# Moving weight additions, a stripe, a fill of ones and the first block loads in a graph network kernel

## The diff under test

Each of the last 34 pauses holds one weight addition instead of two; two more stand behind the last window, and 288 instead of 280 are issued ahead of the experts, so that 252 instead of 212 run beside layer 1. The ones of the matching's operands are written by ScalarE instead of VectorE. GpSimd's stripe (the source of the weight blocks' fill) is made behind its 25 gathers of x instead of ahead of them, and so is the mask `later`. The out-degree's first six windows are no longer made ahead of the matching but in it, and the spreading of layer 0's slice weights comes after the digits. In layer 1 the loads of the first two count blocks are issued ahead of those of its weights, and TensorE waits for the weights at their first use.

```diff
--- before.py
+++ after.py
@@ -41,7 +41,7 @@
 NT = 98
 PARTS = 4
 BLOCK_CELLS = 128 * N
-BEFORE_EXPERTS = 280
+BEFORE_EXPERTS = 288
 HEADS, GROUPS = 8, 64
 C4 = HEADS * GROUPS // 128
 DIGITS = 5
@@ -462,8 +462,9 @@
 
 
 FILLS = 2
-PAUSES, IN_PAUSE = 34, 2
+PAUSES, IN_PAUSE = 34, 1
 EARLY = PAUSES * IN_PAUSE
+BEHIND = 2
 ACT_FILLS = 6
 GATHERS = 2
 
@@ -490,6 +491,8 @@
     for k in range(IN_PAUSE):
         if w >= NW - PAUSES:
             add_weight(nc, g, pool, (w - (NW - PAUSES)) * IN_PAUSE + k)
+    if w == 0:
+        pool.wait_ge(e.striped, 1)
     for j in range(FILLS * w, min(FILLS * (w + 1), T)):
         pool.dma_start(g.weight_cells[j * 128:(j + 1) * 128, :],
                        e.stripe[:, e.middle - j * P:e.middle - j * P + N]).then_inc(g.weights_filled, 16)
@@ -502,10 +505,12 @@
     def _(pool):
         for w in range(NW):
             add_window(nc, g, pool, w, e)
+        for t in range(EARLY, EARLY + BEHIND):
+            add_weight(nc, g, pool, t)
         pool.wait_ge(g.counts_added, 16 * (EC + 1))
         g.heavy.fetch(pool)
 
-    add_weights(nc, g, EARLY, BEFORE_EXPERTS)
+    add_weights(nc, g, EARLY + BEHIND, BEFORE_EXPERTS)
 
 
 def load_edges(nc, g, tag, sp, raw, loads, loaded):
@@ -567,21 +572,21 @@
                 for j in range(ACT_FILLS, T):
                     pool.dma_start(g.count_cells[j * 128:(j + 1) * 128, :],
                                    e.marks[:, MIDDLE - j * P:MIDDLE - j * P + N]).then_inc(g.counts_filled_too, 16)
-                nc.gpsimd.memset(e.stripe[:, :], 0.0).then_inc(blank, 1)
-                pool.wait_ge(blank, 1)
-                pool.affine_select(out=e.stripe[:, MIDDLE:MIDDLE + P], in_=e.stripe[:, MIDDLE:MIDDLE + P],
-                                   compare_op=ALU.not_equal, fill=1.0, base=0, pattern=[[-1, P]],
-                                   channel_multiplier=1).then_inc(striped, 1)
-
-                nc.gpsimd.memset(e.later[:, :], 0.0).then_inc(blank, 1)
-                pool.wait_ge(blank, 2)
-                pool.affine_select(out=e.later[:, :], in_=e.later[:, :], compare_op=ALU.is_gt, fill=-2.0, base=0,
-                                   pattern=[[-1, 128]], channel_multiplier=1).then_inc(e.later_ready, 1)
                 pool.wait_ge(rows_known, 32)
                 for t in range(T):
                     pool.indirect_dma_start(out=g.XN[:, t, :], out_offset=None, in_=x_dram[:, :],
                                             in_offset=bass.IndirectOffsetOnAxis(ap=i_dst[:, t:t + 1], axis=0)
                                             ).then_inc(e.dst_gathered, 16)
+
+                nc.gpsimd.memset(e.later[:, :], 0.0).then_inc(blank, 1)
+                pool.wait_ge(blank, 1)
+                pool.affine_select(out=e.later[:, :], in_=e.later[:, :], compare_op=ALU.is_gt, fill=-2.0, base=0,
+                                   pattern=[[-1, 128]], channel_multiplier=1).then_inc(e.later_ready, 1)
+                nc.gpsimd.memset(e.stripe[:, :], 0.0).then_inc(blank, 1)
+                pool.wait_ge(blank, 2)
+                pool.affine_select(out=e.stripe[:, MIDDLE:MIDDLE + P], in_=e.stripe[:, MIDDLE:MIDDLE + P],
+                                   compare_op=ALU.not_equal, fill=1.0, base=0, pattern=[[-1, P]],
+                                   channel_multiplier=1).then_inc(striped, 1)
 
             @block.sync
             def _(sp):
@@ -604,6 +609,10 @@
                 for j in range(ACT_FILLS):
                     act.dma_start(g.count_cells[j * 128:(j + 1) * 128, :],
                                   e.marks[:, MIDDLE - j * P:MIDDLE - j * P + N]).then_inc(g.counts_filled, 16)
+                rows = 2 * DIGITS + 1
+                for side in e.side:
+                    for j in range(Earlier.RING):
+                        nc.scalar.copy(side[:, j, :], g.ones[0:rows, 0:1].broadcast_to([rows, WT * 128]))
 
             @block.tensor
             def _(pe):
@@ -613,8 +622,6 @@
                 last.then_inc(ids_turned, 1)
                 e.slices.multiply(pe)
                 e.out.open(pe)
-                for n in range(e.out.EARLY):
-                    e.out.add(pe, n)
 
             @block.vector
             def _(dve):
@@ -627,8 +634,6 @@
                 dve.drain()
                 nc.vector.memset(pad[:, EC + 1:ET], 1.0)
                 nc.vector.tensor_scalar(pad[:, EC:EC + 1], g.iota_p[:, :], float(EREST), None, ALU.is_ge)
-                for side in e.side:
-                    nc.vector.memset(side[:, :, :], 1.0)
                 nc.vector.memset(e.value[:, :, 0], 1.0)
                 dve.wait_ge(loaded, 96)
                 nc.vector.tensor_copy(fsrc[:, :], raw[:, 0, :])
@@ -661,8 +666,6 @@
                 nc.vector.tensor_tensor(g.cell_off[:, :], g.cell_off[:, :], pad[:, :], ALU.mult)
                 dve.drain()
                 nc.vector.tensor_tensor(g.cell_id[:, :], g.cell_off[:, :], g.trash[:, :], ALU.add).then_inc(ids_ready, 1)
-                e.slices.spread(dve)
-
                 dve.wait_ge(ids_turned, 1)
                 ids = pturn[0:NT].rearrange("p c n -> p (c n)")
                 x1, x2, x3, nh, nl = (digits[0:NT, r, :] for r in range(DIGITS))
@@ -694,6 +697,8 @@
                 nc.vector.tensor_scalar(nh, hi, 256.0, None, ALU.mult).then_inc(digits_made, 1)
                 nc.vector.scalar_tensor_tensor(out=nl, in0=hi, scalar=-256.0, in1=sq, op0=ALU.mult,
                                                op1=ALU.subtract).then_inc(digits_made, 1)
+                e.slices.spread(dve)
+                dve.drain()
                 for k in range(PARTS - 1):
                     of = weights[:, :] if k == 0 else rest[:, :]
                     nc.vector.tensor_copy(e.value[:, :, k + 1], of)
@@ -703,8 +708,6 @@
                         dve.drain()
                 e.slices.finish(dve)
                 e.out.start(dve)
-                for n in range(e.out.EARLY):
-                    e.out.hots(dve, n)
     return e
 
 
@@ -767,8 +770,6 @@
 
 class OutDegrees:
 
-
-    EARLY = 6
 
     def __init__(self, nc, g, sb, ps, sem):
         self.nc, self.g = nc, g
@@ -1106,8 +1107,7 @@
                         last = nc.vector.tensor_tensor(hots[:, n % 2, :, k, :], hots[:, n % 2, :, 0, :],
                                                        e.value[:, cols, k:k + 1].broadcast_to([128, U, T]), ALU.mult)
                     last.then_inc(hot_ready, 1)
-                    if e.out.EARLY + n < NW:
-                        e.out.hots(dve, e.out.EARLY + n)
+                    e.out.hots(dve, n)
                     if n >= 1:
                         same.close(dve, n - 1)
                     for norm in norms:
@@ -1148,8 +1148,7 @@
                                                     hots[:, n % 2, u].rearrange("p a t -> p (a t)"),
                                                     start=False, stop=False, skip_group_check=True)
                         last.then_inc(hot_used, 1)
-                        if e.out.EARLY + n < NW:
-                            e.out.add(pe, e.out.EARLY + n)
+                        e.out.add(pe, n)
                 e.out.close(pe)
                 nc.tensor.matmul(pdeg[0:P, 0:PARTS * T], nothing[:, 0:P], nothing[:, 0:PARTS * T], start=False,
                                  stop=True).then_inc(opened, 1)
@@ -1734,12 +1733,13 @@
 
         @block.sync
         def _(sp):
-            for out, name in ((w2, "W2"), (w3, "W3"), (w4, "W4")):
-                sp.dma_start(out[:, :], a["L1_gnn_" + name]).then_inc(w_loaded, 16)
-            for out, name in ((b1, "b1"), (b2, "b2"), (b3, "b3"), (b4, "b4")):
-                sp.dma_start(out[:, :], a["L1_gnn_" + name].partition_broadcast(128)).then_inc(w_loaded, 16)
             sp.wait_ge(cleared, 1)
             for j in range(T):
+                if j == 2:
+                    for out, name in ((w2, "W2"), (w3, "W3"), (w4, "W4")):
+                        sp.dma_start(out[:, :], a["L1_gnn_" + name]).then_inc(w_loaded, 16)
+                    for out, name in ((b1, "b1"), (b2, "b2"), (b3, "b3"), (b4, "b4")):
+                        sp.dma_start(out[:, :], a["L1_gnn_" + name].partition_broadcast(128)).then_inc(w_loaded, 16)
                 if j == RESIDENT + STREAMED - 1:
                     sort.load(sp, a)
                 if j >= RESIDENT + STREAMED:
@@ -1801,12 +1801,13 @@
             def multiply(p, j):
                 m = TURN[p] + j
                 out, w, rows = {0: (64, w2, 128), 2: (128, w3, 64), 3: (D, w4, 128)}[p]
+                if m == 0:
+                    pe.wait_ge(w_loaded, 16 * 7)
                 pe.wait_ge(turn_read, m + 1)
                 if m >= 2:
                     pe.wait_ge(made_read, m - 1)
                 nc.tensor.matmul(psL[0:P, m % 2, 0:out], uT[0:rows, m % 2, :], w[0:rows, :], start=True, stop=True).then_inc(made, 1)
 
-            pe.wait_ge(w_loaded, 16 * 7)
             pe.wait_ge(cleared, 1)
             for p in range(4):
                 if p == 1:
```

## The computation

```python
def gcn_conv(x, src, dst, W, b, n):              # layer 1, four times; layer 2 is alike, with edge weights
    h = x @ W
    deg = jnp.zeros((n,), h.dtype).at[dst].add(1.0)
    dinv = jax.lax.rsqrt(jnp.maximum(deg, 1e-12))
    norm = dinv[src] * dinv[dst]
    msg = h[src] * norm[:, None]
    return jax.ops.segment_sum(msg, dst, num_segments=n) + b
```

## Where the time went without the edit

| what | before |
| --- | --- |
| time, median of 3 | 4079.09 us |
| profiled execution | 4079.29 us, span 4077.5 us |
| busy: PE, DVE, ACT, POOL | 74%, 43%, 25%, 58% |
| mean granted TensorE clock | 0.861 |
| chain that ended last: PE, POOL, DVE, issue | 46%, 15%, 15%, 10% |
| POOL count additions, L483 | x391, 645.6 us busy, 155.3 us idle before |
| POOL weight additions, L1194 | x391, 633.5 us busy, 214.8 us idle before |
| fills with ones on VectorE, L631 | 2 of 3.47 us |

### Its profile

The page is one execution under the profiler, slowest core; times in us unless marked ns, Lnnn a source line. Parts: engine busy times, 40 slices in busy tenths (PEclk is TensorE's granted clock), DMA queues, the critical chain, the costliest instruction groups (busy, mean ns, idle before and its releaser), DMA issues.

```text
span 4077.5 us, 49188 instructions
## 1 busy us (share of the span) xinstructions
PE 3033.3 (74%) x16263; PEld 2191.1 (54%) x16264; DVE 1742.9 (43%) x4545; ACT 1012.4 (25%) x2147; POOL 2347.7 (58%) x1900
## 2 busy tenths in 40 slices
PE   4999976474487895798259999979997454455698
PEld 3555553353257655787148878865553233334465
DVE  6555535734376675110811212234443343444344
ACT  1666632202346541233301100012220000001121
POOL 5888888888776770677666556630002666663121
PEclk9999997677799995899579999989998576766799
DMA  6663232122456654787344443320215333335332
GB/s 248 177 193 70 5 38 1 0 18 2 116 142 167 150 119 118 198 213 211 52 106 142 142 131 125 128 79 31 71 58 169 90 94 91 96 91 137 102 122 76
DMA packets 284516, 440.11 MB, mean 108 GB/s; under 512 B 167039, under 2 KB 213523, under 8 KB 270565
## 3 DMA queue, kind: packets, MB, share of 16 engines
q1 hardware_dynamic: 118978, 285.09, 22.3%
q0 software_dynamic: 164448, 147.39, 19.2%
q10 hardware_dynamic: 864, 4.80, 0.3%
HBM read 318.97 MB, written 117.63 MB: 107 GB/s over the span
## 4 chain that ended last, share of the span: by engine, by line
PE 46%; POOL 15%; DVE 15%; issue 10%; DVEq 4%; another core or an unknown queue 4%; DMA 4%; ACT 2%; SPq 1%; ACTq 0%; POOLq 0%; PEldq 0%; PEld 0%
PE g_acc L2219 11%; POOL count_cells L483 9%; POOL weight_cells L1194 5%; PE f2m_pR L2900 4%; PE same_scores L1014 4%; PE g3g_pp L1255 3%; DVE X L1281 3%; PE f3e_pH L3230 3%; PE f2m_pR L2872 3%; PE f3e_pY L3239 3%; PE g_acc L1772 2%; PE same_scores L1018 2%; DMA weight_cells<-added_weight,added_row 1%; PE f1e_pY L2649 1%
## 5 line engine op out<-in xcount | busy, mean ns | idle before, releaser
L1194 POOL DMA_INDIRECT weight_cells<-added_weight,added_row x391 | 633.5, 1620 | 214.8 <-issue 116.3
L1242 POOL DMA_INDIRECT g3g_got<-relations,g3g_idx x416 | 401.3, 965 | 610.8 <-ACTq L101 424.0
L483 POOL DMA_INDIRECT count_cells<-cells_count,added_row x391 | 645.6, 1651 | 155.3 <-issue 121.5
L2219 PE MATMUL g_acc<-g_H,g_blocks 125*125 125x256 f32 x2500 | 558.7, 382 | 49.4 <-DMA g_blocks<-weight_cells 44.7
L2219 PEld LDWEIGHTS g_acc<-g_H,g_blocks 125*125 125x125 f32 x2500 | 468.2, 189 | 120.9 <-issue 50.8
L1255 PE MATMUL g3g_pp<-g3g_got,g3g_hot 128*125 128x256 f32 x832 | 312.7, 522 | 292.0 <-issue 137.4
L2130 POOL DMA_INDIRECT slots_dram<-sort_rec,sort_row x392 | 379.0, 967 | 246.8 <-issue 119.5
L1255 PEld LDWEIGHTS g3g_pp<-g3g_got,g3g_hot 128*125 128x125 f32 x832 | 192.4, 253 | 412.8 <-issue 356.4
L1281 DVE TENSOR_TENSOR X<-X,g3g_pp 125x256 f32 x416 | 175.1, 421 | 343.6 <-issue 166.1
L1029 ACT ACTIVATE X<-same_scores 128x128 bf16<-128x128 f32 (+7 forms) x392 | 254.7, 650 | 172.0 <-PE same_scores L1018 134.9
L1843 ACT CAST g_blocks<-g_blocks 128x3125 f16<-128x3125 uint16 x85 | 235.9, 2794 | 90.6 <-DMA g_blocks<-count_cells 90.2
(11 more groups left out here) (728 smaller groups left out, 5648.8 us busy)
## 6 DMA issues: line engine op xcount, KB each, us to landing
g_blocks<-weight_cells SPq DMA_DIRECT2D x50, 1562.5 KB
g_blocks<-count_cells SPq DMA_DIRECT2D x85, 781.2 KB, 10.9
weight_cells<-edges_stripe POOLq DMA_DIRECT2D x25, 1562.5 KB
f1e_w<-in_L_ffn_w SPq DMA_DIRECT2D x68, 512.0 KB
relations<-f2m_ys SPq DMA_DIRECT2D x25, 896.0 KB
f_w<-in_L_ffn_w SPq DMA_DIRECT2D x16, 1024.0 KB
count_cells<-edges_XT POOLq DMA_DIRECT2D x19, 781.2 KB
f1e_b<-in_L_ffn_b SPq DMA_DIRECT2D x68, 128.0 KB
```

What stands on the lines that cost most here:

```text
L483: pool.indirect_dma_start(out=rows, out_offset=bass.IndirectOffsetOnAxis(ap=g.cell_row[:, t:t + 1], axis=0), in_=g.cell_count[:, t:t + 1], ...
L1194: pool.indirect_dma_start(out=rows, out_offset=bass.IndirectOffsetOnAxis(ap=g.cell_row[:, t:t + 1], axis=0), in_=g.cell_weight[:, t:t + 1] ...
L1242: pool.indirect_dma_start(out=got[:, j, :], out_offset=None, in_=table[:, :], in_offset=bass.IndirectOffsetOnAxis(ap=idx[:, n:n + 1], axis ...
L2219: last = nc.tensor.matmul(acc[0:P, i % 3, 0:D], blocks[0:P, i % BLOCKS, t * P:(t + 1) * P], H[p][0:P, t, :], start=(t == 0), stop=(t == T ...
```

## A guess before measuring

Up to layer 1, GpSimd's successive additions were taken to set the end. Gains of 70 us up to layer 1 and 16 behind the experts, less 6 for contention, made 80 us, so 4000 us, range 3972 to 4040.

## On the chip

The edit saved 2.0% of the run time.

The kernel after takes 3999.21 us (median of 8 runs, 3990.43 to 4013.95), before 4079.81 us (8 runs beside them): a ratio of 0.9802, interval 0.9787 to 0.9817. The profiled execution has a span of 3996.0 us (4077.5 before); TensorE is busy for 3031.0 us (3033.3), GpSimd for 2357.1 us (2347.7), and the mean granted clock is 0.867 (0.861). So no work was saved: 80 us of waiting went.

What follows compares the result with a forecast made beforehand.

Steps and rivals of the forecast that it cites:

- The late pauses: GpSimd's pauses before layer 1: 32 additions of 1.84 us removed, 59 us, less 4 us given back for waits.
- Behind the experts: Weight additions after the experts' gathers: eight fewer remain, a group of eight taking 16.2 us, so 16 us gained.
- The start: Ahead of layer 0's matching: matching may start some 20 us earlier; load latency takes some, leaving 15 us.
- two fills and a slow cast: VectorE at the start: two fills of 3.47 us leave, and its 7.37 us cast no longer runs beside GpSimd's stripe memset.
- the allowance: At the start: load latency behind the fills takes some of the 20 us, leaving 15 us.
- Layer 0 ready ahead of GpSimd: Before layer 1: layer 0, shifted like the start, ready at 967 us; layer 1 begins at about 980.
- Forty additions more beside layer 1: Beside layer 1: 252 additions instead of 212 need 547 us and fit with 30 us to spare; 6 us charged for contention.
- the way to a slower kernel that the prediction feared: Single-filler pauses wait for landings and the 40 additions, slowed by the gating's loads, delay the experts' gathers: about 4100 us.
- Layer 1's blocks ahead of its weights: Layer 1's load order: gives nothing, since VectorE there waits for the sort's loads, which keep their place.

## Afterwards

### Why the prediction was right

Forecast were 4000 us, a gain of 80; measured were 3999.21 us, a gain of 80.6. The main cause is the one forecast: GpSimd's chain of indirect additions set both the start of layer 1 and that of layer 2, and the change takes additions out of both places. With the additions alone moved, and all else as before, the kernel took 4007.51 us against 4080.22 (ratio 0.9804, interval 0.9771 to 0.9836); with all of the rest and the additions as before it took 4073.14 us (0.9975, 0.9958 to 0.9992). The two gains, 72.7 and 7.1 us, add up to 79.8 of the whole 80.6. So about nine tenths of the gain are the additions'.

Point by point:

- **The late pauses, forecast 55 us (32 additions of 1.84 us, less 4 for waits).** Measured 54.8 us from the first to the last window's start (943.6 to 888.8). GpSimd hardly stood still in these windows before, while VectorE had stood for 68.14 us when layer 1 began; an addition taken out of the pause is off the path at full price as long as something else covers the landing. One filler nearly does: over the seven traces, windows without a filler, with one and with two took 17.3, 17.1 and 18.7 us in the median, and 16.9, 16.6 and 18.4 us at the least, so the second filler was the one that cost. The Trainium skill (Perfetto Trace Analysis, "DMA Instruction — SWDGE (GPSIMD)") says that the profiler's end of such an instruction is when its descriptors are written, not when the data has moved; the trace agrees, with 1.54 us for the addition's row and 2.12 us more until the landing released the next window.

- **Behind the experts, forecast 16 us.** From the experts' first gather to the last weight addition the time fell from 442.8 to 425.9 us, 17 us. Put back to 280 additions ahead of the experts, this stretch took 440.9 us and the kernel 4018.05 us. Layer 2's first blocks are loaded at once when the last addition lands, so a group of eight there is worth its 16.4 us.

- **The start, forecast 15 us.** This is the term that was mis-sized: 6.8 us. The forecast let the matching start some 20 us earlier, since two fills and a slow cast leave VectorE and GpSimd's gathers of x end sooner, and took 5 us off for loads that land behind the fills of the count blocks. The matching's first loads were issued 15.7 us earlier, and the allowance was too small: the DMA engines are full until 70 us in either kernel, the digits now took 11.3 us from their load to the first product instead of 2.45, and 8.9 of the 15.7 us went there. Of the reasons, the gathers held, and the two fills and the cast (7.37 us, now 0.35) did not: VectorE was ready at 41.5 us instead of 50.1 and then waited, as before, until some 4 us after the last gather was issued. That gather came 6.5 us earlier, since the stripe now stands behind it; some 9 us more came from a part of the change that the prediction left out of this sum, the out-degree's six windows that VectorE no longer makes ahead of the matching. This split is read from the traces; none of the parts was run by itself. With GpSimd's 19 fills of the count blocks moved behind its stripe the first product came at 54.60 us instead of 70.85, but the first count addition then waited for the fills, until 93.88 instead of 81.70, and the kernel took 4026.32 us.

- **Layer 0 ready ahead of GpSimd, forecast at 967 against 980.** Measured: VectorE waits for 8.88 us until 988.89, and TensorE's last product of layer 0 ended at 978, so layer 0 was done at 980, and GpSimd still sets when layer 1 starts. The 13 us of room forecast came out at 9. Layer 0 was not shifted like the matching's start, as the forecast had it: it ended 1.9 us earlier than before, not 15, nor the 6.8 of the start.

- **Forty additions more beside layer 1, forecast to fit with 30 us to spare and 6 us of contention.** They fit: 252 additions took 569.3 us (995.51 to 1564.79), 2.26 us each where the forecast had 2.17 and the kernel before took 2.19, and GpSimd stood for 6.04 us before the experts' first gather (113.86 before). Of the 30 us to spare, 6 are left. No contention shows: from layer 1's first instruction to that gather it was 581.9 us instead of 584.0; the four traces with 252 additions have 581.9 to 585.7, the three with 212 or 244 have 583.5 to 584.0. So the gathers were not pushed back, which was the way to a slower kernel that the prediction feared.

- **Layer 1's blocks ahead of its weights, forecast nothing.** Nothing was found: with the weights first again the stretch from layer 1's first instruction to the experts' first gather took 585.7 us, against 581.9 to 585.4 us for kernels with the blocks first. The reason given holds: TensorE began on the blocks some 6 to 8 us earlier, but VectorE waited 22.6 to 24.3 us for the sort's loads either way.

That the sum came out exact is luck: two errors met. The start gave 8 us less than forecast, and the stretch from layer 1 to the experts' gather 8 us more (2 us gained, within the spread of like kernels, where 6 were charged). The range would have held either alone.

The lines that carried it are these, of GpSimd's timeline before and after, at the experts' first gather:

```profile
1634.01 1.01 POOL L2565 DMA_INDIRECT f1e_xs<-table,f_node  x1 [113.86 <-DVEq L101]
```

```profile
1570.83 1.01 POOL L2566 DMA_INDIRECT f1e_xs<-table,f_node  x1 [6.04 <-DVEq L101]
```

GpSimd had 113.86 us of idle time in one place and was the last to finish in two others; the change moves work out of those two into the idle time, of which 6.04 us are left.

What stays open is VectorE's wait ahead of its step on the slice weights (L762), 11.6 to 21.0 us. TensorE's last product for it explains 6.8 to 6.9 us of that in the five kernels with the new start and nothing in the two with the old one; 4.8 to 14.1 us remain. In all seven traces the step begins 3.6 to 4.4 us after the issue of GpSimd's last gather of x, whenever TensorE had finished (42 to 48 us) and whether or not the fills were under way. What ties it to the gathers wasn't shown. No run took it away by itself.

### What to carry to other kernels

Before adding filler work to a wait, measure how long the wait is, and put in just what covers it: here one addition of 1.84 us nearly covers a wait of 2.12 us for a landing, and the second cost 1.7 us in each of 33 windows. When one engine sets the end in two places and is idle in a third, moving its work there is worth the full price of each piece, until the idle time is gone; read that room from the idle time ahead of its next stage. An earlier issue of a small load is worth little while a large transfer fills the DMA engines. Work taken off an engine gives nothing where that engine then waits: VectorE was ready 8.6 us earlier here and waited for something else.

### What the runs showed of the hardware

- SyncE's loads of the digits, of 6 and 10 KB, took 2.45 us from the first issue to the first product with the DMA engines almost free, 4.3 us with the fills just issued, and 11.3 us with GpSimd's fills and gathers at 338 to 404 GB/s. The Trainium skill (DMA: Bandwidth & Descriptors, "SWDGE vs HWDGE vs iDMA") says that a DMA engine round-robins between the queues that software and hardware fill; in the trace with the fills behind the stripe the matching went on with digits loaded meanwhile while the fills kept the engines full from 60 to 90 us (TensorE busy for 28.60 of 30 us), so small loads did not wait for all of the 15 MB; the latency above still grew several-fold.
- VectorE's cast of 128x392 from int32 took 7.37 us beside the last of GpSimd's fills and its memset of the stripe (5.22 us), ending 0.22 us after that memset, and 0.35 us when it ran at 10.04 us and the stripe came later.
- One execution's tail is not a measure of a change of some microseconds: from the last weight addition to the end of the span it was 1995 to 2008 us in the seven traces, in no relation to what was changed.
